# The rounded high part of the MLP's inner layer by a second Gelu on ScalarE instead of a cast on VectorE

**Profile.** How to read it: one execution, slowest core, us unless ns; L and a number is a source line. 1 busy time by engine, 2 the same in 40 slices (tenths; PEclk the granted TensorE clock), 3 DMA queues, 4 the chain that set the end, 5 groups by cost and what they waited for, 6 DMA issues and landing times.

```text
span 928.2 us, 18778 instructions
## 1 busy us (share of the span) xinstructions
PE 887.6 (96%) x5624; PEld 799.2 (86%) x5624; DVE 692.9 (75%) x1514; ACT 406.3 (44%) x824; POOL 226.6 (24%) x226
## 2 busy tenths in 40 slices
PE   5198899999999999999999999999999999999998
PEld 3087799999989999999999999999999999999987
DVE  5879868779586876958687696877769687776833
ACT  3455454434445443444544345354534535353321
POOL 2727222131312213131221303122120312212110
PEclk8679999999999999999999999999999999999999
DMA  7927425244352533524252343426335342623100
GB/s 221 316 69 207 129 81 161 89 114 146 85 158 75 157 96 105 156 85 157 69 164 93 100 156 92 147 73 167 94 93 161 96 140 80 158 96 93 59 19 23
DMA packets 139144, 110.92 MB, mean 120 GB/s; under 512 B 13556, under 2 KB 114548, under 8 KB 139124
## 3 DMA queue, kind: packets, MB, share of 16 engines
q1 hardware_dynamic: 139124, 110.69, 40.8%
HBM read 102.26 MB, written 8.39 MB: 119 GB/s over the span
## 4 chain that ended last, share of the span: by engine, by line
PE 89%; DVE 4%; issue 2%; SPq 2%; DMA 1%; POOL 1%; ACT 1%; DVEq 0%; POOLq 0%
PE h_ps L808 38%; PE acc L825 36%; PE small L902 3%; PE sc L860 2%; PE turn L833 2%; PE wide L842 1%; PE wide L840 1%; PE wide L844 1%; PE wide L923 1%; PE wide L921 1%; PE wide L833 1%; PE sc L875 1%; DMA w2e_raw<-in_we 1%; DVE w_lo L626 1%; DMA w2e_raw<-in_ub 1%
## 5 line engine op out<-in xcount | busy, mean ns | idle before, releaser
L500 ACT ACTIVATE h_ps<-h_ps,cols 128x256 f32<-128x256 f32 x256 | 114.7, 448 | 430.0 <-PE h_ps L808 429.8
L687 DVE CAST h_hi<-h_ps 128x256 fp32r<-128x256 f32 x256 | 108.6, 424 | 183.9 <-ACT h_ps L500 178.6
L825 PE MATMUL acc<-w2e_hi,h_hi 128*128 128x512 f32 x512 | 212.5, 415 | 0.1
L825 PE MATMUL acc<-w2e_lo,h_hi 128*128 128x512 f32 x512 | 201.3, 393 | 0.0
L825 PE MATMUL acc<-w2e_hi,h_lo 128*128 128x512 f32 x512 | 200.7, 392 | 0.0
L808 PEld LDWEIGHTS h_ps<-x3T_hi,w_hi 128*128 128x128 f32 x1024 | 156.7, 190 | 21.1 <-DVE w_lo L626 1.1
L808 PE MATMUL h_ps<-x3T_lo,w_hi 128*128 128x256 f32 x1024 | 165.3, 284 | 0.0
L808 PE MATMUL h_ps<-x3T_hi,w_lo 128*128 128x256 f32 x1024 | 165.1, 284 | 0.0
L808 PE MATMUL h_ps<-x3T_hi,w_hi 128*128 128x256 f32 x1024 | 164.3, 283 | 0.8 <-DVE w_lo L626 0.8
L808 PEld LDWEIGHTS h_ps<-x3T_lo,w_hi 128*128 128x128 f32 x1024 | 141.8, 192 | 0.0
L808 PEld LDWEIGHTS h_ps<-x3T_hi,w_lo 128*128 128x128 f32 x1024 | 141.6, 192 | 0.0
(11 more groups left out here) (135 smaller groups left out, 1132.0 us busy)
## 6 DMA issues: line engine op xcount, KB each, us to landing
w2e_raw<-in_we SPq DMA_DIRECT2D x256, 128.0 KB, 2.4
xt<-in_x SPq DMA_DIRECT2D x16, 512.0 KB, 3.5
out_x<-res SPq DMA_DIRECT2D x32, 256.0 KB, 2.1
ub_sb<-in_ub SPq DMA_DIRECT2D x31, 256.0 KB, 4.0
lnb_sb<-in_lnb SPq DMA_DIRECT2D x31, 256.0 KB, 5.4
dw_sb<-in_dw SPq DMA_DIRECT2D x31, 256.0 KB, 3.4
uw_sb<-in_uw SPq DMA_DIRECT2D x31, 256.0 KB, 4.9
lng_sb<-in_lng SPq DMA_DIRECT2D x31, 256.0 KB, 3.9
```

What stands on the lines that cost most here:

```text
L500: act.activation(h_slot(t), h_slot(t), ACT.Gelu, bias=b1_sb[:, t:t + 1]).then_inc(gelu_made, 1)
L687: dve.tensor_copy(h_hi[:, t % 2, :], h_slot(t)).then_inc(h_hi_made, 1)
L825: last = pe.matmul(acc[j][:, :], v[:, t % 2, j * P:(j + 1) * P], w[:, t, cols], start=(t == 0 and i == 0), stop=(t == HC - 1 and i == 2))
```

**Timings so far.**

- time, median of 3 runs: 929.2 us (928.87 to 929.42)
- span of the profiled execution: 928.2 us
- TensorE busy (matmul): 887.6 us, 96%
- VectorE busy: 692.9 us, 75%
- ScalarE busy: 406.3 us, 44%
- GpSimd busy: 226.6 us, 24%
- chain that ended last: TensorE 89%, VectorE 4%, the rest below 3% each

**Reference program.**

```python
def _L3_cond_ref(x, indices, W1, b1, W2, b2, We, be):
    # IN, HID, OUT, PART, E = (512, 2048, 512, 128, 8)
    h = jax.nn.gelu(jnp.einsum('bni,ih->bnh', x, W1) + b1, approximate=False)
    shared_x = jnp.einsum('bnh,ho->bno', h, W2) + b2
    We_sel = We[indices]
    be_sel = be[indices]
    expert_x = jnp.einsum('bnh,bhp->bnp', h, We_sel) + be_sel[:, None, :]
    return jnp.concatenate([shared_x, expert_x], axis=-1)
x = x + _L0_cond_ref(...)   # masked attention pooling
x = x + _L1_cond_ref(...)   # adapter chosen by profile, then layer norm
x = x + _L2_cond_ref(...)   # 2D stencil and a logistic term
x = x + _L3_cond_ref(...)   # the MLP above
```

**Change tried.** ScalarE computes Gelu twice from the same PSUM values: first into `h_hi` (rounded on writing), then in place into PSUM. The cast of VectorE and its wait go; VectorE only subtracts. The wait that keeps `h_hi` from being overwritten before its matmuls are done is now made by ScalarE too, and ScalarE waits for its own first Gelu before the second overwrites the input.

```diff
@@ scalar engine, step
                     if mlp:
                         n = HC * p + t
                         act.wait_ge(h_done, n + 1)
+                        if not (first and t < 2):
+                            act.wait_ge(out_done, n - 1)
+                        act.activation(h_hi[:, t % 2, :], h_slot(t), ACT.Gelu, bias=b1_sb[:, t:t + 1]).then_inc(h_hi_made, 1)
+                        act.wait_ge(h_hi_made, n + 1)
                         act.activation(h_slot(t), h_slot(t), ACT.Gelu, bias=b1_sb[:, t:t + 1]).then_inc(gelu_made, 1)
@@ vector engine, step
                         dve.wait_ge(gelu_made, n + 1)
                         if not (first and t < 2):
                             dve.wait_ge(out_done, n - 1)
-                        dve.tensor_copy(h_hi[:, t % 2, :], h_slot(t)).then_inc(h_hi_made, 1)
-                        dve.wait_ge(h_hi_made, n + 1)
                         dve.tensor_tensor(h_lo[:, t % 2, :], h_slot(t), h_hi[:, t % 2, :].bitcast(F32),
                                           ALU.subtract).then_inc(h_lo_made, 1)
```

**After the run.** The kernel needs nearly the same time, 0.28% more.

The changed kernel takes 932.1 us (median of 9 runs, 930.59 to 933.08) against 929.2 us (median of 9 runs too, 928.51 to 930.25). The medians are 2.9 us apart; the ratio is put at 1.0028, with a 95% interval of 1.0019 to 1.0036, which is 2.6 us. The kernel is slower, clear of noise. The forecast was 928.4 us, no change, with 931.0 us as the upper bound.

A forecast was written before the change was run, and what follows sets the result against it. TensorE was taken to bound the kernel from 120 us until the last pair. First-pair gains of 1.4 and 0.4 us against 1.0 us lost in the middle pairs gave -0.8 us: 928.4 us, range 926.2 to 931.0 us.

The forecast's parts named there:

- TensorE bounds the middle pairs, and relieving VectorE buys nothing there: From 120 us until the last pair: TensorE busy all 335.00 us, so moving 256 casts off VectorE gains nothing by itself.
- The chain of one tile stays as long: Gelu, high part, low part of one tile: 0.45 + 0.42 + 0.42 us becomes 0.45 + 0.45 + 0.42 us.
- The two narrow places: In each of 14 middle pairs ScalarE gets later at two places: 0.07 us a pair, 1.0 us in all.
- the split of x3: Low part of x3 ends 443.99 us, weights load 444.41 us: 0.42 us of room for about 0.45 us of delay.
- the place behind the table load: Low part ends 453.83 us, its matmul starts 453.99 us: 0.16 us of room for about 0.1 us of delay.
- The first pair gains 1.8 us: First pair: 1.4 us off TensorE's wait before the stencil product, without three VectorE casts, plus 0.4 us from other waits.
- 0.4 us more from other waits: First pair: other waits may shrink a little too, counted as 0.4 us, an estimate of one more cast.
- The strongest way to the other side: Both places overrun by 0.2 us in every middle pair, 5.6 us, against 1.4 us gained: 933.4 us.
- The chance of slower: Whole kernel slower by over 0.2%: chance 0.12, against 0.60 for within 0.2% and 0.28 for faster.

**Why the prediction was wrong.**

Of the sum that was forecast, 1.8 us gained in the first pair against 1.0 us lost in the middle pairs, both terms missed: the first pair gained nothing, and the middle pairs lost 2.35 us.

**The main cause: two short waits of TensorE in every middle pair, 0.17 us in all.** The changed kernel takes 932.1 us against 929.2. A pair takes 54.42 us before and 54.59 us after; over the 14 pairs from the second's start to the sixteenth's this is 14 x 0.168 = 2.35 of the 2.6 us. One wait is at the first matmuls of a pair that need the low part of x3 (x3 is the MLP's input, whose high and low parts ScalarE and VectorE make at the end of the pair before), the other at the outer product of tile 2, behind the two table loads of ScalarE around its exponentials. At both, ScalarE's second Gelu makes the low part that TensorE needs come later than it used to. With only three of the sixteen tiles of a pair (1, 2 and 15) cast on VectorE again, the pair took 54.42 us; with tile 15 alone 54.46 us; with the second Gelu kept out of the first pair only, 54.58 us and the kernel was 2.3 us slower than before. So the loss is neither a cost of each second Gelu nor a matter of the first pair. What is left, 0.25 us by the ratio and 0.15 us between the two profiled executions, was not taken apart.

**TensorE bounds the middle pairs, and relieving VectorE buys nothing there: right.** VectorE's busy time fell by 104 us, and by TensorE's own mark no middle pair got shorter. (The step between VectorE's additions at the start of the fifteenth and the sixteenth pair did, from 54.28 to 53.95 us. That addition stands behind the split of x3 in VectorE's queue, and at the last pair the split ends earlier; TensorE's load shows no gain there.)

**The chain of one tile stays as long: nearly right.** From the start of the Gelu to the end of the low part it was put at 0.45 + 0.42 + 0.42 us before and 0.45 + 0.45 + 0.42 us after. The Gelu that writes to SBUF takes 474 ns, not 448 ns, and 0.50 us pass from its start to that of the second; the old cast took 0.46 us from start to start. That is 0.04 us more a tile. It counts only where there is no room, but at tile 2 it is part of the 0.05 us. The Trainium skill says on its page "ScalarE: Activation LUTs", "Step-by-step: what each stage is for", that ScalarE reaches PSUM faster than SBUF; the groups agree, 448 ns into PSUM and 474 ns into SBUF, though the second also rounds its output, and no run here separates the two.

**The two narrow places: the mechanism was right, the size was wrong.** The forecast named both, the split of x3 and the place behind the table load, from the room that the timeline showed, and put them at 0.07 us a pair, 1.0 us in all. They cost 0.17 us a pair, over twice as much.
- At the split of x3 the room was 0.42 us, taken from the end of the low part to the start of its weight load. The delay was taken as one Gelu, 0.45 us, so only 0.03 us would be left over. Two things were missing. The delay is the 0.50 us from start to start, with the wait between the two Gelus, since the second may overwrite the input only when the first has read it. And the weight load didn't start at the instant at which its operand was ready: it began 0.05 us after the end of the low part. 0.50 + 0.05 - 0.42 = 0.13 us. Measured: the load came 0.14 us late, and casting the high part of tile 15, the tile ahead of this split, on VectorE again took 0.12 us off the pair.
- Behind the table load the room was taken as 0.16 us, up to the start of the matmul at 453.99 us. What has to wait is the weight load ahead of it, which started at 453.96 us before, and it came 0.06 us behind the end of the low part once that was what it waited for. The real room was 453.96 - 453.83 - 0.06 = 0.07 us. The delay was about 0.12 us: the table load at tile 1 starts later by a Gelu, most of which vanishes in the 0.44 us that ScalarE waited there for VectorE's maximum, and the rest, 0.08 us, arrives at tile 2, which adds its own 0.04 us. 0.12 - 0.07 = 0.05 us, as measured.

**The first pair gains 1.8 us: wrong, and the largest miss of the sum.** It was read off TensorE's wait of 2.6 us before the stencil product, which three casts fewer on VectorE (at 91.68, 95.68 and 101.11 us; the first pair ends at 117 us, not at about 110) should shorten by 1.4 us, with 0.4 us more from other waits. That wait didn't shrink: it was 2.63 us before and 2.66 us after. TensorE only came to it earlier. VectorE's casts were indeed in front of the stencil product, and without them the stretch between adapter and stencil became 0.9 us shorter (16.88 to 16.01 us in the two kernels that differ in the first pair's form, 17.46 to 16.00 us between the kernel before and the changed one). But ahead of this stretch stands a transfer of weights. Its request hangs on GpSimd, GpSimd hangs on ScalarE's weight splits, and ScalarE was now later: counted from its tanh in the first pair, 0.59 us at the split, 0.82 us at the end of GpSimd's addition and at least 1.0 us at the landing, in all four traces of the new form. TensorE's wait at the adapter product behind that transfer grew from 1.07 to 2.03 us. With the second Gelu in the first pair alone the kernel took 929.95 us beside 929.8 us for the kernel before (ratio 0.9997 to 1.0017). The forecast looked only at the one wait that VectorE's backlog ends and not at what ScalarE, which gets longer, feeds at the start of the pair.

**The strongest way to the other side was the right one in kind.** It let both narrow places overrun by 0.2 us each in 14 pairs, 5.6 us, against 1.4 us gained; 0.17 us for both, 2.35 us, without the gain in the first pair, is what happened. The chance of slower was 0.12 and the upper bound 931.0 us, both too low: the sum set a gain read from one wait against a loss for which the margins were nil, and a loss that comes back in each pair should have had the wider share of the range.

**What to carry to other kernels.**

- Where the busiest engine has no gaps, count the room of everything that feeds it, and count it from the end of the producer to the start of the first instruction that reads its result (here the weight load, not the matmul), less the handoff, which is 0.05 to 0.06 us here. A room of 0.42 us doesn't take a delay of 0.50 us, and a shortfall of 0.1 us comes back in each round of a loop.
- Moving work from the fuller to the emptier helper is no gain by itself. What matters is which in-order queue stands in front of the bound engine at the narrow places; here keeping the cast on VectorE in 3 tiles of 16 gave the middle pairs their old period.
- For a loss of 0.3% read the period of the loop between two markers: it is good to 0.01 us, while single runs of one kernel scattered over 2 to 3 us, and the busy column showed 335.00 of 335.00 us both times. Take the mark from the bound engine, or between places that are alike: VectorE's addition shifted by 0.3 us at the last pair, where TensorE's load did not.

**What the hardware showed.**

- A short stall of TensorE shows as a longer matmul: no matmul of the middle pairs had a wait listed, and the matmuls on the low part of x3 went from a mean of 284 to 286 ns over 1024 of them. The row of their weight loads does show it, with 1.0 us of idle time after and 0.0 us before:

```profile
L810 PEld LDWEIGHTS h_ps<-x3T_lo,w_hi 128*128 128x128 f32 x1024 | 141.7, 192 | 1.0
```

- A stretch of lower clock can hide a gain. In the profiled run of the changed kernel the stencil product came at 101.47 us, over 1 us earlier than the 102.63 us of before, and the second pair began at 117.10 us against 117.06 us. Between 100 and 115 us the granted clock was 0.77 of full speed instead of 0.89, so more of the stretch ran at 1.2 GHz and less at 2.4 GHz, after TensorE had been idle for 2.66 us, as it had been before the change (2.63 us). From the stencil product to the second pair's first load it took 15.40 us; the five other traces took 14.13 to 14.22 us. In the three other kernels with the same first pair the clock was 0.89 there, so the new form of the first pair doesn't bring it by itself, and it is no part of the main cause. What it cost, the changed kernel's trace had gained at the start of that pair: from the first MLP matmul to the tanh 4.74 us against 6.36 us, with a clock of 1.00 against 0.74 from 54 to 58 us.

```profile
100.00:115.00 15.00, 12.37 (x66) 11.09 (x67) 12.44 (x24) 4.91 (x10) 1.03 (x1) 0.89 0.29 88
```

```profile
100.00:115.00 15.00, 13.53 (x66) 12.06 (x67) 10.02 (x18) 5.54 (x11) 1.03 (x1) 0.77 0.29 89
```

These are the table by stretch for the kernel before (upper) and after (lower); the clock is the third number from the end.
